# A six-layer linear-attention kernel: logits in 32-row tiles and four banks, the feed-forward's first product ahead of attention, states spread by ScalarE

## What was changed

The logits of one unit are one function now. Queries and keys each have 16 pairs of head and feature group in four groups of 32 rows; every product of logits takes one 32-row group to 64 columns. Their outputs lie in four banks: queries in G0 and G1, keys in X0 and X1, which also hold the scores, so that the logits wait for pw. The columns of Wk (and bk) are swapped by pairs of 32-row groups, and the row group of the keys' product with it. The products h0 and h1 go to G2, and hidden (the feed-forward's first product) comes ahead of attend. The transposed keys come ahead of the feed-forward's second product, which is parted around the output product. ScalarE spreads the states, in four activations at the head of its step. The quantised product goes to X2. Waits whose condition follows from others are left out. VectorE's order in a step is changed with it.

```diff
-        bank_of = {"kt": X[:, 0, :], "h0": X[:, 1, 0:T], "h1": X[:, 1, T:2 * T], "wo": X[:, 1, :],
-                   "x0": X[:, 2, :], "z1": X[:, 2, :], "z2": X[:, 2, :], "eT": X[:, 2, :], "e": G[2],
-                   "qk": G[2], "l0": G[0], "l1": G[1], "ff": G[2], "ff_last": G[0],
+        bank_of = {"kt": X[:, 0, :], "kl0": X[:, 0, 0:T], "kl1": X[:, 1, 0:T], "wo": X[:, 1, 0:T], "e": X[:, 2, 0:T],
+                   "h0": G[2][:, 0:T], "h1": G[2][:, T:2 * T], "h0_last": X[:, 1, 0:T], "h1_last": X[:, 1, T:2 * T],
+                   "x0": X[:, 2, :], "z1": X[:, 2, :], "z2": X[:, 2, :], "eT": X[:, 2, :],
+                   "qk": G[2], "ql0": G[0][:, 0:T], "ql1": G[1][:, 0:T], "ff": G[2], "ff_last": G[0],
                    "wo_last": X[:, 0, :], "v": G[3], "h2": G[3][:, 0:T], "h3": G[3][:, T:2 * T],
                    "bias_rest": G[2], "warm": G[0]}
+
+        def hidden_bank(b, k):
+            return bank_of[f"h{k}_last" if k < 2 and b >= U - 2 else f"h{k}"]
...
-            def logits(f, j):
-
-                to = [bank_of["l0"], bank_of["l1"]]
-                if j == 1:
-                    if f > 0:
-                        logits_read(f - 1, 0)
-                        logits_read(f - 1, 1)
-                    ck.wait("copies_ready", f, 1, 1)
-                    pe.wait_ge(s["coef_ready"], 2 * (f // NB + 1))
-                half = [slice(0, HALF), slice(HALF, P)]
-                for g in range(NG):
-                    mm(to[g][:, j * T:(j + 1) * T], coef[half[g], f // NB, j, :], lin[half[g], j, :], start=True, stop=False,
-                       tile_position=(HALF * g, 0), skip_group_check=True)
-                if j == 1:
-                    ck.wait("squares_ready", f, 1, 1)
-                for g in range(NG):
-                    last = mm(to[g][:, j * T:(j + 1) * T], cst[half[g], C_NEG:C_NEG + P], sq[half[g], j, :], start=False, stop=True,
-                              tile_position=(HALF * g, 0), skip_group_check=True)
-                if j == 0:
-                    last.then_inc(s["logits_ready"], 1)
+            def logits(f):
+
+                if f > 0:
+                    ck.wait("pw_ready", f - 1, 2, 2)
+                else:
+                    pe.wait_ge(s["coef_ready"], 2)
+                ck.wait("copies_ready", f, 1, 1)
+
+                def each_tile(what, weights_of, start):
+
+                    for j in range(2):
+                        for to in range(SUB):
+                            row = to ^ j
+                            rows = slice(HC * row, HC * (row + 1))
+                            out_rows, in_cols = (slice(HALF * (i % 2), HALF * (i % 2 + 1)) for i in (to, row))
+                            last = mm(bank_of[f"{'qk'[j]}l{to // 2}"][out_rows, :], weights_of(j)[rows, in_cols], what[rows, j, :],
+                                      start=start, stop=not start, tile_position=(HC * row, HALF * (to % 2)), skip_group_check=True)
+                    return last
+
+                each_tile(lin, lambda j: coef[:, f // NB, j, :], True)
+                ck.wait("squares_ready", f, 1, 1)
+                each_tile(sq, lambda j: cst[:, C_NEG:C_NEG + P], False).then_inc(s["logits_ready"], 1)
...
             def scores(a, g):
 
 
-                ck.wait("k_features", a, 2, g + 1)
                 ck.wait("q_masked", a, 8, 4 * (g + 1))
                 if g == 0:
-                    ck.wait("pw_ready", a - 1, 2, 2)
-                    ck.wait("ktok_stored", a, 1, 1)
                     ck.wait("t1_ready", a - 1, 1, 1)
...
             def attend_states(a):
 
-                ck.wait("state_ready", a, 1, 1)
-                ck.wait("q_features", a, 2, 2)
...
             def attend(a):
 
-                ck.wait("pw_ready", a, 2, 2)
+                if a == U - 1:
+                    ck.wait("pw_ready", a, 2, 2)
...
+                if b >= U - 2:
+                    ck.wait("pw_ready", U - 1, 2, 2)
+                    ck.wait("t1_ready", b, 1, 1)
                 hi, lo = up_hi[:, b // NB % 2, :], up_lo[:, b // NB % 2, :]
                 for k in range(FB):
-                    if k == 0:
-                        ck.wait("pw_ready", min(b + 1, U - 1), 2, 2)
-                        ck.wait("t1_ready", b, 1, 1)
+                    if k == 0 and b == U - 1:
+                        ck.wait("relu_ready", b - 1, 2, 2)
                     if k == 2:
                         ck.wait("v_biased", min(b + 2, U - 1), 1, 1)
-                    if k % 2 == 0 and b == U - 1:
-                        ck.wait(("relu_ready", "high_relu_ready")[k // 2], b - 1, 2, 2)
-                    to, cols = bank_of[f"h{k}"], slice(k * P, (k + 1) * P)
+                        if b == U - 1:
+                            ck.wait("high_relu_ready", b - 1, 2, 2)
+                    to, cols = hidden_bank(b, k), slice(k * P, (k + 1) * P)
                     mm(to, hi[:, cols], h1_hi[:, :], start=(k % 2 == 0), stop=False, skip_group_check=True)
                     mm(to, lo[:, cols], h1_hi[:, :], start=False, stop=False, skip_group_check=True)
-                    if k % 2 == 0:
-                        continue
-                    if k == 1:
-                        ck.wait("h1_lo_ready", b, 1, 1)
-                    for j in (k - 1, k):
-                        mm(bank_of[f"h{j}"], hi[:, j * P:(j + 1) * P], h1_lo[:, :], start=False, stop=True, skip_group_check=True)\
-                            .then_inc(s["hidden_ready"], 1)
+                ck.wait("h1_lo_ready", b, 1, 1)
+                for k in range(FB):
+                    mm(hidden_bank(b, k), hi[:, k * P:(k + 1) * P], h1_lo[:, :], start=False, stop=True, skip_group_check=True)\
+                        .then_inc(s["hidden_ready"], 1)
...
             def feed_down(b, ks=range(FB)):
 
                 to = bank_of["ff" if b < U - 1 else "ff_last"]
-                if b < U - 1:
+                if b == U - 2 and ks[0] == 0:
                     ck.wait("t2_ready", b - 1, 1, 1)
-                for e in range(NB):
-                    if b + 1 == quant_step(Q_PRODUCT, e):
-                        ck.wait("e_rescaled", e, 1, 1)
                 for k in ks:
-                    if k < 2:
-                        ck.wait("relu_ready", b, 2, k + 1)
-                    else:
+                    if k == 0:
+                        ck.wait("relu_ready", b, 2, 2)
+                    if k > 1:
                         ck.wait("high_relu_ready", b, 2, k - 1)
...
-                ck.wait("squares_ready", quant_step(Q_PRODUCT, e) + 1, 1, 1)
                 to = bank_of["e"]
...
-                    logits(g.f, 1)
-                    logits(g.f, 0)
+                    logits(g.f)
+                if g.quant(Q_TURN) is not None:
+                    transpose_quantised(g.quant(Q_TURN))
+                if g.b is not None:
+                    hidden(g.b)
+                product = g.quant(Q_PRODUCT)
+                if product is not None:
+                    multiply_quantised(product)
                 if g.a is not None:
                     attend(g.a)
-                if g.quant(Q_TURN) is not None:
-                    transpose_quantised(g.quant(Q_TURN))
-                if g.quant(Q_PRODUCT) is not None:
-                    multiply_quantised(g.quant(Q_PRODUCT))
-                if g.b is not None:
-                    hidden(g.b)
-                if g.more:
+                if g.f is not None:
+                    transpose_keys(g.f)
+                if g.more and product is None:
                     transpose_z("z2", g.c, z2, "z2_ready", "z2_transposed")
                 if g.pre is not None:
                     transpose_z("x0", g.pre, z0[:, g.pre, :], "z0_ready", "z0_transposed")
                     if g.pre == 0:
                         keep_warm(1)
-                if g.f is not None:
-                    transpose_keys(g.f)
+                if g.b is not None:
+                    feed_down(g.b, range(0, 3))
                 if g.a is not None:
                     project_out(g.a)
                 if g.b is not None:
-                    feed_down(g.b)
+                    feed_down(g.b, range(3, FB))
+                if g.more and product is not None:
+                    transpose_z("z2", g.c, z2, "z2_ready", "z2_transposed")
...
+            def spread_states(a):
+
+                ck.wait("state_summed", a, 1, 1)
+                ck.wait("attended", a - 1, 1, 1)
+                sums = cum[:, a % 2, :].rearrange("p (g v e s) -> p g v e s", g=NG, v=2, e=D1)
+                heads = st[:, :, :, :].rearrange("p c t (g v e) -> p g t v e c", g=NG, v=2)
+                for t in range(2):
+                    for n in range(2):
+                        at = C_STATE + (4 * t + n) * D1
+                        act.activation(heads[:, :, t, n, :, :], sums[:, :, n, :, 0:NH], ACT.Copy, scale=cst[:, at:at + 1])\
+                            .then_inc(s["state_ready"], 1)
 
...
                     split_heads(0)
```

(95 more changed lines are left out.)

5 lines of the change are left out of this document (removed).

## The computation

```python
def _favor_phi(x, omega):                      # x: (b, 16 heads, s, 8)
    x = x * D_HEAD ** (-0.25)
    u = einsum('bhsd,dm->bhsm', x, omega)      # 8 projections
    nrm = 0.5 * sum(x * x, axis=-1, keepdims=True)
    return concatenate([exp(u - nrm), exp(-u - nrm)], axis=-1) * M_FEAT ** (-0.5)   # 16 features

# _causal_linear_attention(Qp, Kp, V), num: causal sum over keys of (Qp . Kp) V; den: the same without V
#   return num / (den + 1e-6)
for l in range(6):                             # d_model 128, d_ff 512
    q, k, v = heads(out @ Wq[l] + bq[l]), heads(out @ Wk[l] + bk[l]), heads(out @ Wv[l])
    a = _causal_linear_attention(_favor_phi(q, omega[l]), _favor_phi(k, omega[l]), v)
    h1 = _layer_norm(out + a @ Wo[l] + bo[l], g1[l], be1[l])
    y = relu(h1 @ W1[l] + bf1[l]) @ W2[l] + bf2[l]
    out = _layer_norm(h1 + y, g2[l], be2[l])

# beside it: xn quantised to int8 by its row's largest value, times an int8 weight, rescaled, plus bias
return x + attention_stack(xn) + quantised_product(xn)      # xn = layernorm(x); x is (8, 1024, 128)
```

## Where the time went without the edit

| | before |
|---|---|
| median of 3 runs | 318.4 us (317.78 to 318.97) |
| profiled execution, its own time | 317.33 us |
| its span, slowest core | 315.5 us (all cores 313.2 to 315.5) |
| granted TensorE clock, by core | 0.984 to 0.991 |
| PE busy | 287.5 us (91%) |
| PEld busy | 253.7 us (80%) |
| DVE busy | 270.1 us (86%) |
| ACT busy | 205.5 us (65%) |
| POOL busy | 216.8 us (69%) |
| chain that ended last | PE 55%, DVE 29%, issue 10%, DMA 2%, POOL 2% |

### One profiled run, no edit

One profiled execution on the slowest core, in us unless ns is written; L12 is line 12 of the kernel. 1 busy time (PEld: TensorE's weight loads), 2 busy tenths in 40 slices (PEclk: granted clock), 3 DMA queues, 4 the chain that ended last, 5 costly groups with the idle time before them and its releaser, 6 DMA issues.

```text
span 315.5 us, 16769 instructions; the slowest of 8 cores (313.2 to 315.5 us)
## 1 busy us (share of the span) xinstructions
PE 287.5 (91%) x7006; PEld 253.7 (80%) x7006; DVE 270.1 (86%) x818; ACT 205.5 (65%) x503; POOL 216.8 (69%) x360
## 2 busy tenths in 40 slices
PE   7699999999999999999999999999999999999691
PEld 5478978888888889888888888888888789888491
DVE  3679699989989989999988998998898898896976
ACT  3556857777667678667578677588577487586130
POOL 6558476877767867867768868778767777765142
PEclk9997999999999999999999999999999999999978
DMA  4612211012211011210111310110120100000001
GB/s 115 190 33 38 27 35 39 11 29 25 40 36 31 18 29 22 44 34 20 32 30 18 45 34 19 35 29 17 37 44 19 32 5 3 4 5 2 19 3 51
DMA packets 11899, 10.26 MB, mean 33 GB/s; under 512 B 1328, under 2 KB 11568, under 8 KB 11824
## 3 DMA queue, kind: packets, MB, share of 16 engines
q1 hardware_dynamic: 11824, 9.19, 14.2%
HBM read 8.66 MB, written 0.52 MB: 29 GB/s over the span
## 4 chain that ended last, share of the span: by engine, by line
PE 55%; DVE 29%; issue 10%; DMA 2%; POOL 2%; SPq 1%; DVEq 0%; ACT 0%; POOLq 0%
PE G L560 12%; DVE st L838 8%; PE G L395 6%; DVE z L804 5%; PE G L400 5%; PE B L473 4%; PE B L485 4%; PE X L499 4%; PE B L461 4%; DVE pw L813 2%; PE X L427 2%; DMA xin<-in_x 2%; PE X L536 2%; POOL rstd L1146 2%; PE X L543 1%
## 5 line engine op out<-in xcount | busy, mean ns | idle before, releaser
L713 ACT ACTIVATE qm<-G,e_masked 128x256 f32<-128x256 f32 x192 | 72.8, 504 | 0.0
L1144 POOL TENSOR_TENSOR vep<-mv,powers 128x2 f32<-128x2 f32 x52 | 10.2, 196 | 57.8 <-DVE mv L799 57.6
L560 PE MATMUL G<-w,relu 128*128 128x128 f32 x384 | 48.2, 279 | 0.3 <-DVE relu L998 0.3
L1184 POOL COPY vbd<-vtok 32x256 f32<-32x256 f32 x96 | 43.7, 455 | 5.3 <-DVE vtok L888 0.8
L560 PEld LDWEIGHTS G<-w,relu 128*128 128x128 f32 x384 | 45.8, 195 | 0.6 <-DVE relu L998 0.5
L1195 POOL TENSOR_TENSOR hs<-z,r 128x256 f32<-128x256 f32 x24 | 35.6, 1484 | 14.1 <-DVE z L804 14.1
L804 DVE TENSOR_SCALAR z<-t,mv,rstd 128x128 f32<-128x128 f32 x88 | 33.5, 421 | 11.1 <-POOL rstd L1146 10.9
L701 ACT ACTIVATE feat<-G,e_bias 128x256 f32<-128x256 f32 x48 | 20.1, 470 | 31.2 <-PE G L400 29.0
L1146 POOL TENSOR_TENSOR rstd<-vep,powers 128x2 f32<-128x2 f32 x52 | 36.6, 705 | 4.1
L665 ACT ACTIVATE lin<-G 128x512 f32<-128x512 f32 x24 | 14.3, 597 | 35.3 <-PE G L381 35.3
L395 PE MATMUL G<-lin,coef 64*128 64x256 f32 x192 | 31.9, 399 | 4.5 <-issue 4.1
(11 more groups left out here) (116 smaller groups left out, 775.3 us busy)
## 6 DMA issues: line engine op xcount, KB each, us to landing
r<-in_rows SPq DMA_DIRECT2D x20, 112.0 KB, 3.8
w<-in_weights SPq DMA_DIRECT2D x15, 115.0 KB, 2.3
w<-in_weights SPq DMA_DIRECT2D x10, 115.5 KB, 2.2
w<-in_weights SPq DMA_DIRECT2D x10, 96.0 KB, 2.0
w<-in_weights SPq DMA_DIRECT2D x1, 576.0 KB, 10.1
xin<-in_x SPq DMA_DIRECT2D x4, 128.0 KB, 6.9
result<-x_tok SPq DMA_DIRECT2D x4, 128.0 KB, 1.8
r<-in_rows SPq DMA_DIRECT2D x1, 384.0 KB, 9.1
```

What stands on the lines that cost most here:

```text
L560: last = mm(to[:, n * P:(n + 1) * P], relu[:, k, n * P:(n + 1) * P], weights(b, W_2 + k * P), start=(k == 0 and n == 0), stop=(k == FB - 1 ...
L713: act.activation(qm[:, g, e, :], bank_of[("l0", "l1")[g]][:, 0:T], ACT.Exp, bias=e_masked[:, e, f // NB, g:g + 1]).then_inc(s["q_masked"], 1)
L1184: g_.tensor_copy(vbd[part, f % 2, :, :, c * D1:c * D1 + D].rearrange("p n h k -> p (n h) k"), vtok[part, :, :].rearrange("p n (h k) -> p ( ...
```

## Timing with the edit

Run time went down by 6.5%.

The changed kernel takes 297.11 us (median of 4 runs, 295.97 to 298.8) against 318.09 us before (316.75 to 318.97): a ratio of 0.9348, 95% interval 0.9292 to 0.9405. The spans of the cores are 289.9 to 295.2 us, the granted clock 0.965 to 0.994. In some executions, whatever the kernel, the cores of one die show a lower granted clock and the time is some per cent longer; the ratios and intervals in this document leave such executions out, the medians do not (one of 4 runs with the 64-row logits put back and one of 4 with a quarter of the spread; without it these medians are 312.17 and 293.77 us).

The account below looks back on a forecast made before the run. TensorE was taken to set the pace at 11.57 us per unit; savings of 0.9, 0.4 and 0.2 us, partly given back, leave 10.8 us. That is 0.8 us less over 24 units, 19 us: 299 us, range 288 to 310.

Parts of the forecast that it names:

- the logits: TensorE's logits in 32-row by 64-column tiles, eight to the array, take half of 1.92 us: 0.9 us less per unit.
- the issue time: Some 0.2 us of issue time per unit comes off TensorE's path.
- the wait for the spread states: TensorE's wait for the spread states, 9.7 us over 20 units, about 0.4 us each, comes off its path.
- the wait for pw: Key logits share banks with the scores, so logits wait until pw is masked, 0.5 us or more after the states' product.
- neighbouring row tiles write one bank: Strongest counter-case: row tiles serialise in a shared bank, logits stay at 1.9 us, about 322 us; slower had chance 0.06.
- What is given back: Part of TensorE's saving lost: logits wait for pw, and the spread delays ScalarE's copies a little; 0.7 us per unit.
- Busy times: VectorE falls from 270 to 240 us, ScalarE rises from 205 to about 235 us; no engine has much slack.
- TensorE alone sets the pace: In the steady part TensorE paces the kernel, hardly idle in a unit of 11.57 us.

## Review

### Why the prediction was right in the sum and wrong in two of its terms

The prediction was 299 us and the time is 297.1 us, against 318.1 us before. One unit of 256 tokens was forecast to fall from 11.57 to 10.8 us; the same unit fell to 10.86 us, and the mean unit from 12.03 to 10.99 us. Of the terms in that sum, two were right (the logits, the issue time) and two did not come (the wait for the spread states, the wait for pw).

**The main cause.** The kernel is 6.5% faster, first, because the logits cost TensorE 1.05 us per unit and not 1.92 us. With 64-row tiles put back and all else changed, the kernel took 312.5 us: the tiles are worth 5.0 of the 6.5 percentage points (0.985 - 0.9348), about 16 us. Second, because ScalarE spreads the states: that alone, in the kernel before, gave 308.6 us (0.9711), 2.9 points. Between them stands a cost: new banks, new order and left-out waits together, on top of that move, lead from 0.9711 to 0.985, 1.4 points slower. 2.9 - 1.4 + 5.0 = 6.5. The split depends on the path. With the spread put back on VectorE the changed kernel took 315.7 us, so within the new arrangement the move is worth 6.4 points (0.9988 - 0.9348). The new arrangement leans on it: without the move and the narrow tiles it is 5.2% slower than the kernel before.

**The logits: right.** The prediction halved the logits, 0.9 us less, since eight tiles of 32 rows by 64 columns run side by side. Measured: 0.87 us less. Against the tiles it held that neighbouring row tiles write one bank; they overlap nevertheless. With the 64-row tiles put back four records start every 0.43 us (161.59, 162.02, 162.45 us), two at a time, so one of 256 columns streams for about 0.22 us; with the narrow tiles eight start in the same time (144.65, 144.87, 145.08 us). By the Trainium skill (TensorEngine Tiling (Array Packing), Available Configurations) 4x row tiling with 64 columns gives 8 tiles, and this trace agrees. The same page (Gotcha 1: PSUM Pressure) says that different row tiles cannot access the same bank simultaneously. Here the measurement differs: one row tile to a bank would allow four at a time, by estimate 32 x 0.22 / 4 = 1.7 us, and 1.05 us is measured, with two row tiles writing the two halves of 64 partitions of each bank. The prediction's own evidence for this was weaker than it said: it took the product with the states, whose records come every 12 ns where about 30 ns would be the rate of one at a time, but that product also lies in four column tiles, and these alone would allow 30 / 4 = 7.5 ns. (Its 0.107 us for a record of 128 columns, from which the 30 ns come, stands in no row; 16 such records of the feed-forward's second product take 1.95 us, the last of them 0.28, so (1.95 - 0.28) / 15 = 0.11 us each.)

**The wait for the spread states: wrong.** The prediction took 0.4 us per unit for gone. It did not go: the weight loads wait 10.4 us over 21 units for the spread in the changed kernel, 9.7 us over 20 before, and the matmuls themselves 4.9 and 4.8 us. (By its own row the weight loads' wait was 0.49 us each, and the matmuls' was only about 0.25.) The traces put this down to the new order, whose effect on the scan the prediction left out. The move itself does what was hoped: from the start of the scan to that of the product with the states it takes 2.66 us before (160.52 to 163.18) and 2.40 us after (152.11 to 154.51), though ScalarE needs 1.48 us for the spread and VectorE needed 1.25, since VectorE normalised z1 between scan and spread. With only the spread moved, in the old order, the matmuls' wait for st is not listed between 40 and 270 us. But in the new order the scan starts 1.33 us after the product of keys and values (150.78 to 152.11) instead of 0.95 us (159.57 to 160.52; the means are 1.32 and 1.03), since the output product, and with it VectorE's first residual and statistics, comes later. That takes back what the move gave. The move also bought VectorE's time: with the spread back on VectorE the changed kernel's matmuls waited 13.1 us over 20 units for st and 6.9 us for pw.

**What is given back: wrong.** The prediction had the logits wait 0.5 us for pw, because the key logits share banks with the scores. In the changed kernel they never do between 40 and 270 us: pw ends at 144.09 us, the product with the states is issued from 143.69 to 144.38 us, and the logits follow at once. The prediction's own figures say the same when they are added up. It put the end of pw at 152.54 - 1.2 = 151.34 us; the product with the states, started 0.4 us before 151.48 and 0.77 us long, ends at 151.85 us, so pw is 0.5 us early and not late. The waits for pw are real only with the spread on VectorE, where giving the key logits banks of their own brought 332.8 us down to 323.7 us (1.0518 to 1.0188), with the 64-row tiles.

**The issue time: right.** Before, the matmuls of the logits waited 3.6 us over 20 units for nothing that the profile shows, 0.2 us each; the changed kernel's list of waits has no such line for them. Nor has that of the changed kernel with 64-row tiles, so the gain goes with the order, the banks or the left-out waits and not with the tiles.

**How the sum came out.** For the unit of the prediction, from start to start: values product to product with the states 1.76 us before and 2.04 after, from there to the logits 0.99 and 0.69, the logits 1.92 and 1.05, the rest 6.90 and 7.08. Forecast were -0.9, -0.4, -0.2 and 0.7 given back, -0.8 in all; measured were 0.28 - 0.30 - 0.87 + 0.18 = -0.71. The two wrong terms have opposite signs and largely cancel, which is luck. So is a second pair. That unit was one of the shorter ones: one in four took about 12.4 us before and 10.6 us after. In these VectorE had the next layer's coefficients (0.96 us) ahead of its division, and the output product waited about 0.46 us for a_dim; the changed kernel has no such wait between 40 and 270 us, nor has the old order with only the spread moved. So the mean unit fell by 1.04 us and not by 0.8, 22.8 us over 22 units. Against that, the second product of keys and values starts 2.7 us later on the slowest core, at 28.91 instead of 26.25 us. There the granted clock was 0.50 from 12 to 20 us, TensorE's lower level (1.2 GHz), after TensorE had been busy for 1.97 us between 8 and 12 us; on the slowest core of the kernel before it stayed at 1.00 until 24 us, after 3.21 us busy between 8 and 12 us. Six of the eight cores of the changed kernel had less than 0.8 on average between 12 and 16 us, while all cores of the kernel before had 1.00; the one core of the changed kernel that kept 1.00 until 40 us reached that product at 25.58 us. This is one profiled execution of each kernel; why the clock fell, and that it alone made the start later, is not shown.

**Busy times.** Forecast were 240 us for VectorE and 235 us for ScalarE; 247.2 and 236.1 were measured. That no engine would have much slack was right. That TensorE alone sets the pace was too simple: with both large parts undone the kernel lost 35.7 us, nearly the sum of 15.4 and 18.6 us, which fits a loop through TensorE, VectorE and ScalarE in which each piece counts. When the spread was cut to a quarter, only 0.14 us per unit came back, since pw and TensorE's own work ended almost as late.

What stays open is how the 1.4 points divide. The traces point to the order: with 64-row tiles and the spread on ScalarE, the new arrangement has no wait for pw, so the shared banks cost it none that is seen, but its matmuls wait 5.1 us over 20 units for st, where the old order has no such line. No run changed the order or the left-out waits alone.

### What to carry to other kernels

A product with 32-row operands that are laid side by side can run in eight tiles and take about half the time of two 64-row tiles (1.05 against 1.92 us here), if its outputs find enough banks; work out from the starts and ends of the rows whether it will wait for what shares these banks, and check the sign. Before taking a wait for removed, follow what feeds it: here the spread reached TensorE sooner after the scan, but the new order started the scan later. Take the mean over many units rather than one, as the units differ. When two parts of a change each undo half of the gain, run the kernel without both: a sum points to a loop through both, a maximum to two limits side by side.

### What the runs showed of the hardware

GpSimd's multiplication hs takes 1484 ns on average in the kernel before and 1438 ns with the spread back on VectorE, and 743 ns in the changed kernel and 752 ns in the kernel before with the spread on ScalarE alone. Where VectorE spreads the states, from two tensors in SBUF, it begins meanwhile: with the spread on VectorE in the changed kernel the spread ran from 159.45 us, hs began at 159.61 us, VectorE's next instruction started at 160.48 us, and hs ended at 161.11 us, 0.63 us later, which is near the 0.74 us that it takes alone. The Trainium skill (SBUF — State Buffer, SBUF: two separate sides) has it that a VectorE operation with two SBUF inputs and a GpSimd operation that reads SBUF take a shared port pair by turns, held for a whole instruction; the four means agree. GpSimd was not on the path here, but 22 us of its busy time went with the spread.

An activation of 144 elements costs ScalarE almost as much as one of 256: four take 1.48 us, so (1.48 - 0.54) / 3 = 0.31 us apart, where eight of 256 elements take 3.02 us, 0.36 us apart. (The first are the copies of the spread, the second exponentials, so the function differs too.) Spread over four activations the work took 1.48 us, one VectorE instruction did it in 1.25 us.
